# A folded projection computed as 32-row blocks on four row groups, one bank for each group

## What was changed

The products with the block-diagonal matrix become products with its four diagonal blocks alone. Each of the 16 products of 128 rows by 128 columns is now four, on the rows 32g to 32g+31 of the array (g is 0 to 3), with a stationary operand of 32 x 128 and a moving one of 32 x 32; group g writes unit 4r+g's bank in the third r. A unit is now "all blocks of row group g" instead of "all blocks of input rows m"; the copies out of it write runs of 32 numbers, and wait until all four units of their third are done. The units of a third begin when the copies of the units that last used their banks are done.

```diff
--- before.py
+++ after.py
@@ -169,8 +169,12 @@
             at = (c % 2 * 2 + h) * 4 * KEYS[0]
             return key_ring[:, at:at + 4 * KEYS[c]].rearrange("p (k b s) -> p k b s", k=2, b=PAIR)
 
-        def lat_dst(n):
-            return wlat_t[:, n % KC, (n // KC) * D:(n // KC + 1) * D]
+        def lat_dst(u):
+            r, g = divmod(u, GH)
+            return wlat_t[:, :, r * D:(r + 1) * D].rearrange("p m (c g l) -> p g m c l", g=GH, l=HD)[:, g, :, :, :]
+
+        def lat_src(u):
+            return unit_bank(u).rearrange("p (m c l) -> p m c l", m=KC, c=KC)
 
         N_LAT, N_OUT = 3 * KC, KC
         BOUT = N_LAT + N_OUT
@@ -566,17 +570,22 @@
                 if end == KC:
                     mm.then_inc(sem("a_o"), 1)
 
-            def lat_units(first, end):
-                for u in range(first, end):
-                    r, m = divmod(u, KC)
-                    if m == 0:
-                        pe.wait_ge(sem(f"ca_in{r}"), 16)
-                    if u >= 6:
-                        wait_unit(pe, u - 6)
+            def lat_units(r):
+
+                pe.wait_ge(sem(f"ca_in{r}"), 16)
+                if r > 0:
+                    for u in range(4 * r - 6, 4 * r - 2):
+                        if u >= 0:
+                            wait_unit(pe, u)
+                for m in range(KC):
                     for c in range(KC):
-                        mm = nc.tensor.matmul(unit_bank(u)[:, c * P:(c + 1) * P], ca_raw[r][:, c, m * P:(m + 1) * P],
-                                              bd_raw[:, min(r, 1), :], start=True, stop=True)
-                    mm.then_inc(sem("unit"), 1)
+                        for g in range(GH):
+                            rows = slice(g * HD, (g + 1) * HD)
+                            at = (m * KC + c) * HD
+                            mm = nc.tensor.matmul(unit_bank(GH * r + g)[:, at:at + HD], ca_raw[r][rows, c, m * P:(m + 1) * P],
+                                                  bd_raw[rows, min(r, 1), rows], start=True, stop=True)
+                            if m * KC + c == KC * KC - 1:
+                                mm.then_inc(sem("unit"), 1)
 
             def out_units():
                 pe.wait_ge(sem("cp_in"), 16)
@@ -631,7 +640,8 @@
                     pe.wait_ge(sem("kb_out"), 1)
                     pe.wait_ge(sem("cols_out"), 1)
                     pe.wait_ge(sem("blat_out"), 3)
-                    lat_units(0, 2 * KC)
+                    lat_units(0)
+                    lat_units(1)
                 if i == 1:
                     score(i, 1)
                 if k is not None:
@@ -664,7 +674,7 @@
                     f_turn_hidden(j, 1, banks[4])
                 score(i, 3)
                 if i == 0:
-                    lat_units(2 * KC, N_LAT)
+                    lat_units(2)
                     pe.wait_ge(sem("s_out"), 4)
                     weight_mean(0, banks[1])
                 if k is not None:
@@ -830,8 +840,12 @@
                 copy(flat(xn_t), bank).then_inc(sem("xnt_out"), 1)
 
             def unit_out(u):
-                act.wait_ge(sem("unit"), u + 1)
-                copy(lat_dst(u) if u < N_LAT else wout_t[:, u - N_LAT, :], unit_bank(u)).then_inc(sem("unit_act"), 1)
+                act.wait_ge(sem("unit"), GH * (u // GH + 1) if u < N_LAT else u + 1)
+                if u < N_LAT:
+                    done = copy(lat_dst(u), lat_src(u))
+                else:
+                    done = copy(wout_t[:, u - N_LAT, :], unit_bank(u))
+                done.then_inc(sem("unit_act"), 1)
 
             def abs_part(n, which, part, stage, loads):
 
@@ -1220,9 +1234,9 @@
                                   ALU.add).then_inc(sem("qk"), 1)
 
             def unit_out(u):
-                dve.wait_ge(sem("unit"), u + 1)
+                dve.wait_ge(sem("unit"), GH * (u // GH + 1) if u < N_LAT else u + 1)
                 if u < N_LAT:
-                    done = vec.tensor_copy(lat_dst(u), unit_bank(u))
+                    done = vec.tensor_copy(lat_dst(u), lat_src(u))
                 elif u < BOUT:
                     done = vec.tensor_copy(wout_t[:, u - N_LAT, :], unit_bank(u))
                 else:
```

## What the kernel has to compute

```python
qkv = x @ c_attn_w.T + c_attn_b
q, k, v = jnp.split(qkv, 3, axis=2)
...
q, k, v = (heads(q), heads(k), heads(v))      # 16 heads of 32
q_lat = q @ q2l_w.T + q2l_b                   # (32, 32), the same for all heads
k_lat = k @ kv2l_w.T + kv2l_b
v_lat = v @ kv2l_w.T + kv2l_b
```

## Baseline

| | |
|---|---|
| time, median of 3 runs | 556.2 us (554.13 to 557.58) |
| the profiled execution's own time | 557.04 us |
| its span in the trace | 555.1 us |
| TensorE matmul (PE) busy | 529.8 us, 95% |
| TensorE weight load (PEld) busy | 272.3 us, 49% |
| VectorE (DVE) busy | 347.8 us, 63% |
| ScalarE (ACT) busy | 174.7 us, 31% |
| DMA | 128.18 MB, mean 231 GB/s |

### Profiler output for the unedited kernel

One profiled execution on the slowest core, in us unless ns is written; L12 is line 12 of the kernel. 1 busy time (PEld: TensorE's weight loads), 2 busy tenths in 40 slices (PEclk: granted clock), 3 DMA queues, 4 the chain that ended last, 5 costly groups with the idle time before them and its releaser, 6 DMA issues.

```text
span 555.1 us, 8734 instructions
## 1 busy us (share of the span) xinstructions
PE 529.8 (95%) x3474; PEld 272.3 (49%) x3474; DVE 347.8 (63%) x712; ACT 174.7 (31%) x420; POOL 40.0 (7%) x49
## 2 busy tenths in 40 slices
PE   9999998979999999999999999999999999989976
PEld 5765253516444644536453644555453644444544
DVE  5346972985796267744795169735784269528786
ACT  0142115231245212440344114431253114521444
POOL 0000110000100011000200011001100011001010
PEclk9999999989999999999999999999999999999999
DMA  7999999996657835783666655692667560420001
GB/s 301 418 416 409 341 421 415 414 341 249 238 181 262 311 106 195 254 300 140 249 241 233 269 178 178 246 349 82 216 236 275 223 226 12 171 83 0 22 0 39
DMA packets 30761, 128.18 MB, mean 231 GB/s; under 512 B 3969, under 2 KB 4609, under 8 KB 29057
## 3 DMA queue, kind: packets, MB, share of 16 engines
q1 hardware_dynamic: 29280, 126.40, 61.0%
q10 hardware_dynamic: 1440, 1.22, 0.7%
HBM read 125.51 MB, written 2.10 MB: 230 GB/s over the span
## 4 chain that ended last, share of the span: by engine, by line
PE 71%; DMA 14%; DVE 12%; SPq 1%; ACT 1%; issue 1%; POOL 0%; DVEq 0%; ACTq 0%
PE psum L361 24%; PE psum L392 11%; PE psum L405 10%; DMA val_ring<-in_vals 8%; PE psum L356 5%; PE psum L509 4%; PE psum L565 4%; DVE small L1086 3%; DMA b_row<-in_w 3%; PE psum L604 3%; DMA key_ring<-in_keys 2%; PE psum L412 2%; DVE f_arena L1098 2%; PE psum L558 2%; DVE f_arena L1099 2%; PE psum L521 1%
## 5 line engine op out<-in xcount | busy, mean ns | idle before, releaser
L405 PE MATMUL psum<-val_ring,p_t 128*64 128x512 f32 (+1 forms) x416 | 99.2, 611 | 10.4 <-DMA val_ring<-in_vals 10.3
L392 PE MATMUL psum<-key_ring,qk_t 128*64 128x400 f32 (+1 forms) x512 | 92.9, 505 | 1.8 <-DMA key_ring<-in_keys 1.8
L405 PEld LDWEIGHTS psum<-val_ring,p_t 128*64 128x64 f32 (+1 forms) x416 | 26.8, 138 | 73.2 <-issue 44.0
L392 PEld LDWEIGHTS psum<-key_ring,qk_t 128*64 128x64 f32 x512 | 34.2, 136 | 52.9 <-issue 50.1
L361 PE MATMUL psum<-wlat_t,x1n_t 128*128 128x512 f32 x128 | 57.7, 596 | 2.0 <-ACT x1n_t L814 1.9
L872 ACT ACTIVATE arena_a<-arena_a,small 128x64 f32<-128x64 f32 x112 | 37.2, 333 | 33.9 <-DVE small L1157 33.9
L307 POOL TENSOR_TENSOR small<-small 128x1 f32<-128x1 f32 x24 | 17.6, 733 | 418.5 <-DVE small L1016 418.5
L361 PE MATMUL psum<-w_raw,f_arena 128*128 128x512 fp8e4 x192 | 43.6, 380 | 0.0
L361 PEld LDWEIGHTS psum<-wlat_t,x1n_t 128*128 128x128 f32 x128 | 23.7, 190 | 27.5 <-issue 24.5
L814 ACT ACTIVATE x1n_t<-psum 128x512 f32<-128x512 f32 x15 | 8.9, 596 | 73.6 <-PE psum L356 73.6
L361 PEld LDWEIGHTS psum<-w_raw,f_arena 128*128 128x128 bf16 x192 | 18.3, 98 | 27.2 <-issue 7.5
(11 more groups left out here) (216 smaller groups left out, 737.1 us busy)
## 6 DMA issues: line engine op xcount, KB each, us to landing
val_ring<-in_vals SPq DMA_DIRECT2D x96, 512.0 KB, 6.3
key_ring<-in_keys SPq DMA_DIRECT2D x48, 800.0 KB, 6.9
key_ring<-in_keys SPq DMA_DIRECT2D x16, 802.0 KB, 6.3
f_arena<-in_w SPq DMA_DIRECT2D x4, 1024.0 KB, 17.0
val_ring<-in_vals SPq DMA_DIRECT2D x8, 320.0 KB, 5.0
f_arena<-in_fold SPq DMA_DIRECT2D x4, 512.0 KB, 5.3
x_in<-in_x SPq DMA_DIRECT2D x8, 256.0 KB, 2.5
w_raw<-in_w SPq DMA_DIRECT2D x2, 1024.0 KB, 19.1
```

The source lines that it names most:

```text
L392: mm = nc.tensor.matmul(bank[b * T:(b + 1) * T, 0:KEYS[c]], qk_t[:, 2 * h + kk, b * T:(b + 1) * T], key_unit(c, h)[:, kk, b, :], start=(h ...
L405: mm = nc.tensor.matmul(banks[0][b * T:(b + 1) * T, :], p_t[0:r, t, b * T:(b + 1) * T], val_ring[0:r, n % VSLOTS, b, :], start=(t == 0), s ...
```

## On the chip

Slower: a run takes 1.2% more time than it did.

The changed kernel takes 563.35 us (median of 4 runs, 560.5 to 565.27) against 555.55 us for the kernel before in the same comparison. The ratio is 1.0123, with a 95% interval of 1.0079 to 1.0167: 0.8 to 1.7% slower. The profiled execution took 562.39 us with a span of 560.5 us; before it was 557.04 and 555.1.

A forecast was written before the change was run, and what follows sets the result against it. The prediction took the prologue to be bound by its loads; TensorE gains about nothing, the pause is nearly all absorbed, and later copies add 0.4 us to 556.2, giving 556.6 us, range 554.2 to 559.0.

The forecast's parts named there:

- TensorE thus gains about nothing: Projection thirds: 128 small passes at 29 ns take 3.7 us a third, against 3.84 us for today's 32 passes.
- The sum, +0.4 us on 556.2: Whole kernel: the values, and perhaps the weights' rounding on VectorE, move about 0.4 us, giving 556.6 us.
- The price of a pass: Projection thirds: attention scores take 14.4 ns a pass; a stationary 128 wide instead of 64 could double that to 29 ns.
- The slower outcome that the prediction named: Projection thirds: row groups' 128-wide loads take turns, 15 us a third, about 588 us; slower by over 1% had chance 0.11.
- a pause of 0.9 us between the first two thirds: Before the second third: TensorE stands about 0.9 us for copies; 0.76 us idle time and later key waits absorb nearly all.
- 0.4 predicted: After the last third: two ScalarE copies precede the copy of the probabilities, so the values move by about 0.4 us.
- Bound by its loads: Prologue: DMA engines at nine tenths or more from second to ninth slice; scores idle 0.76 us until keys land.
- copies wait for a whole third: Projection thirds: a unit's bank is complete only at its third's end, so the four copies no longer run beside the products.

## Review

### Why the prediction was wrong

The main cause of the outcome: the new products stream only 32 columns each, and under them the granted clock of TensorE fell from 2.4 to 1.2 GHz for 13.6 us from 35.9 us on and for 3.4 us from 56.4 us on. The number that shows it: with the same row groups, passes, loads, waits and copies, but up to 128 columns streamed (over places that later products overwrite), the clock stayed at 1.00 in that stage and the ratio to the kernel before was 1.0003 (0.9973 to 1.0033), against 1.0123 (1.0079 to 1.0167) with 32 columns.

- The step that failed was "TensorE thus gains about nothing", which was taken to mean that it loses nothing. The sum, +0.4 us on 556.2, carried durations measured at clock 1.00 over to a stage in which the change itself lowers the clock, and had no term for that. The attention scores gave the price of a narrow pass, but in the kernel before they run 0.92 us at a stretch, and such rows don't show the clock under whole thirds of them. The second third took 7.05 us in place of 3.74, the scores after it 7.72 us without a wait for keys in place of 6.2 us and 1.84 us of waits, the transposes of the probabilities 2.90 us in place of 1.62; the values began 6.6 us later than before, not 0.4.

- The price of a pass came out. The prediction took 14.4 ns a pass from the attention scores, doubled it for a stationary operand twice as wide, and had 3.7 us for a third. With the clock at full a third took 3.77 us with 128 columns streamed, 29 ns a pass, and 3.77 to 3.90 us with 32. The fourth part of the columns buys no time: the pace didn't depend on them. That the doubling comes from the width isn't shown: a single weight load was recorded at 131 ns for 64 columns and at 187 ns for 128, 1.4 times, and the attention's products also go to two halves of the output rows, which the new ones don't. So the right figure may be partly luck.

- The slower outcome that the prediction named, with a chance of 0.11, was another: weight loads of the row groups in turn, for about 588 us (11 us three times on 556 make 589). It didn't come. With each product on all 128 rows of the weight, 32 columns streamed, a pass took 0.215 us at half the clock; on four row groups it took 0.055 us at the same clock. The Trainium skill (TensorEngine Tiling (Array Packing), section "Key Properties") says that tiles can run their weight loads and matmuls in parallel. This trace agrees, with that factor of 3.9.

- The prediction let the waits for keys absorb nearly all of a pause of 0.9 us between the first two thirds. The pause came as said: 0.88 us with the 128 x 128 products kept and only the waits changed, 0.98 us with 128 columns streamed. How much of it was absorbed differs: with 128 columns streamed the scores began 0.75 us late and the last third still 0.6 us late; with the waits alone the scores began 1.3 us late, 1.0 of it from ahead of the stage, and the last third 0.3 us late. The values began 0.9 and 0.5 us late (0.4 predicted). Each is one execution. The key waits couldn't absorb the clock's loss: they came to 1.84 us between the second and the last third, and the second third and the scores together lost more than twice that.

- "Bound by its loads" was read as slack for TensorE. From 56 to 62 us the loads ran at 0.05 and 0.18 of their share, against about 1.0 before, because the six slots for values were full. Loads that run a fixed number of slots ahead stop with the engine that they feed, so about 5 us stayed to the end of the profiled execution.

- That copies wait for a whole third is not the main cause. With the 128 x 128 products kept and only the waits changed the kernel took 0.1 to 0.7% longer (558.75 us); with the same waits and 128 columns streamed the change was -0.3 to 0.3%. What the waits cost by themselves stays open within that.

The clock account fits. The profiled execution has a mean clock of 0.979 over 560.5 us, so 2 x 0.021 x 560.5 = 24 us at half the clock; the one before has 0.997 over 555.1 us, 3 us. Of the 24 us, 17 are the two stretches named above; the rest lies near 95 and near 545 us, some 3.4 us each. Twenty us more at half the clock take at most 10 us of TensorE's work; the two spans differ by 5.4 us and the medians by 7.8. The Trainium skill (TensorE: Matmul & The Clock Gate, section "HAM oscillation") names idle gaps as what brings the low clock. Here no idle time stood before the first fall, as TensorE's records fill the stretch from 32.9 to 35.9 us and go on at half the clock.

### What to carry to other kernels

Before a product is cut into narrower pieces, look at what it streams, not only at the share of busy time: if the streamed columns don't set the pace, fewer of them save no time, and here the clock of that stage and of the one behind it fell to half under them. A price taken from a single short row doesn't tell the clock under a stage full of such rows. When a kernel with more and smaller instructions is slower than its sum says, read the granted clock in windows before the waits.

### What was not expected of the hardware

A TensorE that its records show as busy without a gap fell to 1.2 GHz: with 32 columns a pass on four row groups (29 ns a pass at the full clock) and with 32 columns a pass on all rows. With 128 columns a pass on the same row groups it stayed at 2.4 GHz, across a pause of 0.98 us. Streaming four times the columns took no longer (3.77 us in the last third, against 3.77 to 3.90 us with 32 columns). In this stage the wider products cost no time, and under them the clock stayed full.
